# Placing the key-maximum blocks behind the up products of the first FFN only, unit by unit

### What does this kernel compute?

```python
# layer 0
h = layernorm(x) * (1 + ca) + sa
x = x + ga * attn0(h)                  # causal, with a distance term
h = layernorm(x) * (1 + cb) + sb
g = (h @ gate_w.T) * gate_s
u = (h @ up_w.T) * up_s
x = x + gb * (((silu(g) * u) @ down_w.T) * down_s)
# layer 1
h = layernorm(x) * (1 + ca) + sa
q, k, v = h @ wq + bq, h @ wk + bk, h @ wv + bv
x = x + ga * ((softmax(q @ k.T * 256 ** -0.5) @ v) @ wo + bo)   # all pairs
h = layernorm(x) * (1 + cb) + sb
x = x + gb * moe(h)
```

### Which lines change?

The list of early blocks is ordered unit by unit, and within a unit by `q`, where before all blocks with `q` = 0 of the four units came first. In the loop over the features of FFN 0 the `blocks(1)` between the gate and the up product is gone; the one behind the up product stays, as do all the others.

```diff
 def early_blocks():
-    first = [b for n in range(HG) for b in pairs_of(1, n) if b[5] == 0]
-    return first + [b for n in range(HG) for q in range(1, NCH - 1) for b in pairs_of(1, n) if b[5] == q]
+    return [b for n in range(HG) for q in range(NCH - 1) for b in pairs_of(1, n) if b[5] == q]
...
         p = tc - 1
         for c in range(NC[0]):
-            out.append(("hg", 0, tc, c))
-            blocks(1)
-            out.append(("hid", 0, tc, c))
+            out += hidden_pair(0, tc, c)
             blocks(1)
```

### What does the profiler show before the change?

How to read it: one execution, slowest core, us unless ns; L and a number is a source line. 1 busy time by engine, 2 the same in 40 slices (tenths; PEclk the granted TensorE clock), 3 DMA queues, 4 the chain that set the end, 5 groups by cost and what they waited for, 6 DMA issues and landing times. The chain is left out here.

```text
span 1519.1 us, 35666 instructions
## 1 busy us (share of the span) xinstructions
PE 1390.8 (92%) x13548; PEld 584.6 (38%) x13548; DVE 1186.1 (78%) x1530; ACT 1033.9 (68%) x1976; POOL 344.4 (23%) x472
## 2 busy tenths in 40 slices
PE   6888898999899899996999999999999999989998
PEld 3543333333333255441233333333333333236665
DVE  6686797888796044899999979997999789717766
ACT  3254676777688833221899989998999889964443
POOL 2501130300100033124140028301400040055225
PEclk9997899999999999997899999999999999999999
DMA  7821120111000003223200200000000000012454
GB/s 227 162 35 40 47 72 25 38 33 50 1 2 2 1 15 71 49 39 65 91 7 7 54 7 7 7 7 6 7 7 7 7 2 2 5 67 88 143 156 145
DMA packets 56868, 68.53 MB, mean 45 GB/s; under 512 B 9819, under 2 KB 52379, under 8 KB 55963
## 3 DMA queue, kind: packets, MB, share of 16 engines
q1 hardware_dynamic: 53635, 57.87, 14.7%
q0 software_dynamic: 3072, 8.39, 1.8%
HBM read 45.26 MB, written 26.74 MB: 47 GB/s over the span
## 5 line engine op out<-in xcount | busy, mean ns | idle before, releaser
L1854 DVE TENSOR_REDUCE mpart<-psum 128x2 f32<-128x1024 f32 (+2 forms) x832 | 913.0, 1157 | 91.8 <-PE psum L1265 74.0
L1582 ACT ACTIVATE probs<-psum 128x512 f32<-128x512 f32 (+1 forms) x1512 | 771.9, 573 | 157.2 <-PE psum L1301 84.2
L1326 PE MATMUL psum<-probs,v_region 128*17 128x256 f32 (+1 forms) x6400 | 502.9, 387 | 18.6 <-ACT probs L1576 9.3
L1265 PE MATMUL psum<-key_region,row_region 50*128 50x512 f16 (+3 forms) x1664 | 323.3, 381 | 46.8 <-DVE mpart L1854 36.7
L1301 PE MATMUL psum<-row_region,key_region 52*128 52x512 f16 (+3 forms) x1664 | 341.5, 380 | 17.6 <-ACT probs L1582 11.9
L1301 PEld LDWEIGHTS psum<-row_region,key_region 52*128 52x128 f16 x1664 | 93.9, 93 | 335.8 <-ACT probs L1582 264.4
L1326 PEld LDWEIGHTS psum<-probs,v_region 128*17 128x17 f32 x6400 | 107.1, 95 | 220.8 <-issue 114.3
L1060 POOL TENSOR_SCALAR mp<-mx 128x16 f16<-128x16 f32 x32 | 10.3, 322 | 647.7 <-DVE mx L1865 617.3
L1265 PEld LDWEIGHTS psum<-key_region,row_region 50*128 50x128 f16 x1664 | 94.8, 94 | 149.2 <-DVE mpart L1854 85.6
L1576 ACT ACTIVATE probs<-psum 128x1024 f32<-128x1024 f32 (+3 forms) x76 | 69.7, 955 | 11.0 <-PE psum L1301 8.5
L1617 ACT ACTIVATE probs<-psum,gate_s 128x512 f32<-128x512 f32 (+1 forms) x24 | 16.4, 682 | 64.9 <-PE psum L1369 64.9
(11 more groups left out here) (196 smaller groups left out, 1358.8 us busy)
## 6 DMA issues: line engine op xcount, KB each, us to landing
parts<-key_region SPq DMA_DIRECT2D x32, 256.0 KB, 3.0
key_region<-parts SPq DMA_DIRECT2D x48, 128.0 KB, 4.3
sorted_x<-in_zero SPq DMA_DIRECT2D x46, 128.0 KB, 2.6
key_region<-sorted_x SPq DMA_DIRECT2D x46, 128.0 KB
sorted_y<-key_region SPq DMA_DIRECT2D x46, 128.0 KB
row_region<-parts SPq DMA_DIRECT2D x144, 32.0 KB
key_region<-in_wmod SPq DMA_DIRECT2D x2, 1536.0 KB, 11.6
x_sb<-in_x SPq DMA_DIRECT2D x4, 512.0 KB, 8.3
```

The costliest lines, as they stand in the source:

```text
L1265: mm = pe.matmul(bank(b + par)[:, 0:w], rows[at, g, hp, r * P:(r + 1) * P], keys[at, g * HP + hp, q * CH:q * CH + w], start=True, stop=not ...
L1326: mm = pe.matmul(psum[32 * h:32 * h + VW, SUM_BANK, lo:hi], v_sb[:, jt, g * HG + h, :], probs[:, (S0[y] + s) % 2, h, lo:hi], start=(jt == ...
L1582: nc.scalar.activation(probs[:, (S0[y] + s) % 2, 2 * hp + par, off:CH], psum[:, e % 3, off:CH], ACT.Exp, scale=SCALES[y]).then_inc(s_p, 1)
L1854: V.tensor_reduce(mpart[:, n % NG, at:at + 2, q:q + 1], psum[:, b:b + 2, 0:w], AX.X, ALU.max).then_inc(drained(*item)[0], 1)
```

### How long did it take before?

| | |
|---|---|
| Time, median of 3 runs | 1518.24 us (1513.48 to 1519.17) |
| The profiled execution: its own time | 1520.89 us |
| The profiled execution: its span | 1519.1 us |
| PE busy | 1390.8 us (92%) |
| DVE busy | 1186.1 us (78%) |
| ACT busy | 1033.9 us (68%) |
| POOL busy | 344.4 us (23%) |
| DVE, the maximum blocks and their merging (L1854), 832 instructions | 913.0 us |

### What did the forecast say?

PE was taken to bound the first FFN, with PE, DVE and ACT close together in the second attention. From 1518.2 us, minus 6 for the FFN plus 8 for the attention gave about 1520 us, range 1510 to 1530.

### Did it help?

The edit cost 0.62% of the run time.

The changed kernel takes 1528.66 us (median of 5 runs, 1525.69 to 1531.42), the kernel before 1518.24 us beside it: a ratio of 1.0062, 95% interval 1.0035 to 1.0089, so slower by 0.6%. The profiled execution took 1526.57 us with a span of 1524.8 us.

The account below looks back on a forecast made before the run.

Parts of the forecast that it names:

- The count of blocks: First FFN: 41 blocks instead of 52, as token chunks 2 and 3 lose 11; 87 instead of 76 go to the second attention.
- the order at no price: Early blocks of the first FFN: going unit by unit changes only which blocks are early; no time was put on it.
- The gain in the FFN: First FFN: 11 blocks fewer at 0.5 us each save about 6 us out of a possible 13.
- The loss in the attention: Second attention: 457 blocks instead of 446 cost 8 us, between 4.2 us at PE's pace and 12.6 us at DVE's.
- DVE's 12.6 us: Second attention: cost of the 11 added blocks if DVE sets the pace, at 1.15 us a block.
- The idle 28 us of DVE: Second attention, 780 to 1180 us: DVE's idle time, counted as room for part of the added blocks.
- the likeliest case: Whole kernel: time within 0.5% of the kernel before, chance 0.63.
- The way to a faster kernel: Attention's idle DVE takes 11 blocks for PE's 4 us, FFN returns 10 us or more: near 1511 us; faster by over 0.5%: 0.16.

### Why was the prediction partly right?

The main cause of the measured slowdown, 1528.66 us against 1518.24 us (ratio 1.0062, 1.0035 to 1.0089): 11 blocks of the maximum move from the first FFN into the second attention, where they cost more than they gave back. Of the 13.4 us that the second attention lost in the profile (595.0 against 581.6 us from its first exponential to its last merge of maxima), 7.9 us lie in the seven units in which a step that could hide two blocks now has three (6.7 us of it went when no step was allowed a third), and 6.1 us in the unit in which PE waits for GpSimd and the clock is down behind the wait; a clock dip that the profile of the kernel before has in another unit, and that of the changed one has not, gives 1.3 us back. The second attention goes through 16 units (512 query tokens and 4 heads each) of 16 steps (128 keys each), and the blocks of later units are spread over these steps.

**The count of blocks: right; the order at no price: only half right.** It was said that the FFN does 41 blocks instead of 52 and that the order only changes which ones. With the new order alone the kernel took 1521.81 us (1.0016, 0.9989 to 1.0042), the attention 581.1 us; with two blocks instead of one behind each up product, 52 in the FFN again, 1519.24 us (0.9984, 0.9960 to 1.0009). But together with the smaller count the order has a price, since it decides where the 87 remaining blocks stand. With the old order and 41 blocks in the FFN, 7 of the 11 fell ahead of the first scores and 4 into the steps, only one step had three blocks, and no merge slid behind the token work; that kernel took 1523.82 us (1.0011, 0.9990 to 1.0031), and its attention 582.9 us, against 1.0062 and 595.0 us with the new order.

**The gain in the FFN: about the right size.** 6 us was forecast, at 0.5 us a block because PE bounds that stretch; the profile gives 4.6 us (187.9 against 192.5 us from the first gate product to the first exponential), 0.42 us a block. From the first gate product to the last one 6.7 us were won (123.2 against 129.9 us, 0.61 us a block, more than PE's own 16.0 us for 39 blocks or 0.41 us each); behind the last gate product 2.1 us were lost again, in a stretch with the clock lower than before (0.63 against 0.74 from 680 to 720 us). That loss is not the eleven blocks': with the new order alone and all 52 blocks that later stretch was as long as in the changed kernel (64.6 and 64.7 us). Against that kernel (195.1 us to the first exponential) the gain is 7.2 us. One profile each does not say which of 4.6 and 7.2 us is the truer one; the forecast lies between.

**The loss in the attention: the step that failed.** It was put as: if DVE sets the pace 12.6 us, if PE does 4.2 us, "scores waiting for ACT soak up some, and DVE has 28 us idle in these 400. I take 8 us." It was 13.4 us in the profile. The forecast went by averages over 400 us, and the price of a block is not an average. A unit of 16 steps with two blocks each takes 38.1 us, 2.38 us a step. In the kernel before nine reductions took 10.29 us in one unbroken stretch, 1.14 us each, so two need 2.29 us, just under the step, and three 3.43 us, 1.05 us over it:

```profile
1062.36 10.29 DVE L1854 TENSOR_REDUCE mpart<-psum 128x2 f32<-128x1024 f32 x9 [0.60 <-PE psum L1265]
```

Seven units with one step of three blocks were 0.8 to 1.9 us longer; in an eighth, where that step came right behind one without a block, nothing was lost. With at most two blocks in a step, and as many blocks in all, the stretch fell from 595.0 to 590.4 us (kernel 1522.81 us, ratio 1.0030, 1.0012 to 1.0049), although unit 4 got 2.2 us longer with two blocks more and a clock dip, and weight loads of PE waited 16.7 us for reductions instead of 35.3 us. That the sum came near DVE's 12.6 us is chance: with eleven reductions cut to 16 keys of 512, DVE was busy 9 us less in the first units and these got only 2.1 us shorter. The idle 28 us of DVE were of no use either, since most of them lie around the starts of units 4 and 8 (in the kernel before, DVE is busy 40.72 of 50 us from 850 us on and 42.23 of 50 from 1000 us on, 17 us idle together), and the spreading kept units 4, 8 and 12 at 26 blocks where 25 or 26 had been.

**The wait that was not foreseen.** It stood in no term of the forecast. Four of the eleven blocks, which the steps before had not taken, moved the merge of unit 9's maxima three steps later, behind GpSimd's work on features and token rows. PE, which takes its list in order, stood 3.72 us at the transposition, and behind that the granted clock was down to its lower level, 1.2 GHz, for a part of the next 10 us (0.69 and 0.63 on average in windows of 5 us). With the transposition alone put three steps later, unit 8 took 45.3 instead of 51.2 us, and the kernel 1521.53 us (1.0020, 1.0001 to 1.0039). Three kernels were profiled with this wait (the changed one, the one with eleven short reductions and the one with at most two blocks in a step), and their unit 8 took 51.2, 51.4 and 51.2 us; the five without it took 45.1 to 47.0 us. The Trainium skill, page "TensorE: Matmul & The Clock Gate", section "What's actually happening", says that the clock gate follows how busy PE has lately been; this trace agrees, the dip comes right behind PE's 3.72 us of idleness and is gone with it. The wait is not the only way to a dip: with two blocks behind each up product the clock was 0.58 from 1055 to 1060 us with no pause of PE above 1.02 us ahead of it, where the kernel before had the same pauses and a clock of 1.00; why is open.

**The total.** The range of 1510 to 1530 us holds the 1528.66 us, near its edge, and the direction of 1520 us was right; but of a forecast change of 2 us 10.4 came, and that the range held it is owed to its width. Slower by over 0.5% had a chance of 0.21; the likeliest case, within 0.5%, is not what the median shows, though the interval (1.0035 to 1.0089) reaches into it. In the profiles the ledger is -2.6 us ahead of the FFN, -4.6, +13.4 and -0.5 us, 5.7 us in all; the medians differ by 10.4 us. The 4.7 us between come from the choice of executions: the profiled one of the kernel before (1520.89 us) lay 2.65 us above its median, that of the changed kernel (1526.57 us) 2.09 us below its own; single executions scatter by more (6.3 us among five of the kernel before, 17.1 us among 31 later ones).

**The way to a faster kernel (1511 us): refuted.** It needed the blocks to fall into DVE's idle time in the attention, and a block between gate and up to be dear. With both blocks behind the up product the time from the first gate product to the first exponential was 194.8 us, against 195.1 us with the same 52 blocks in the same order and eleven of them between gate and up: taking the block out of that place saves nothing that shows.

### What carries over to other kernels?

Price moved work by the slot that it lands in, not by the mean idle time: count how many pieces each step has before and after, and compare one piece more with that step's slack (here 0.09 us under two blocks, so the third cost about 1 us in seven units of eight). After any change of counts, look at which small item of another engine's list has changed its place; one conversion that slid behind 4 us of token work on GpSimd cost 6 of the 13 us, clock included. Free capacity helps only if the placing rule can reach it: a cap of two blocks a step used the light steps and won back 4.6 us in the profile.

### What did the runs show of the hardware?

- The reduction of a block, 128x1024 float32, from PSUM takes 1.22 us alone and 1.14 us in a row (9 in 10.29 us). The Trainium skill, page "VectorE: DVE Perf Modes", section "The perf-mode tier table", lists this operation in the 1x mode only, and another operation in that mode (`tensor_tensor`, float32 in SBUF) with 2293 ns for 2048 elements, 1.12 ns an element. The traces agree: 1143 ns for 1024 elements is 1.12 ns an element.
- A wait of 3.72 us of PE cost 6.1 us of the unit, since the score products behind it took 0.61 us a pair instead of 0.39 us; in the kernel with the later transposition both were gone. Where the clock fell for a few microseconds without such a wait, the unit got about 2 us longer (unit 8 47.0 instead of 45.1 us with two blocks behind each up product, unit 4 47.6 instead of 45.4 us with the short reductions).
- Four exponentials of 128x512 in a row take 2.23 us (23 in 12.81 us) and two reductions 2.29 us, both just below the step's 2.38 us; cutting eleven of the reductions short, 9 us less of DVE, gained 2.1 us.
